# Reordering the first attention layer tile by tile, with one small early load

### What does this kernel compute?

```python
# x: (8, 256, 256).  Attention A: 16 heads of 16, 4 key/value heads, WINDOW = 128, SINK = 4
q, k, v = x @ Wq.T, x @ Wk.T, x @ Wv.T                  # grouped: 4 query heads share one k, v
att = q @ k.T / sqrt(16)
mask = (j <= i) & (j >= i - 127) | (j < 4) & (j <= i)
y = softmax(where(mask, att, -inf)) @ v
x = layernorm(x + y @ Wo.T)
# Part B: 16 heads of 128, rotary, causal; 4 experts of width 256, top 2
h = x + attention(layernorm(x) * w1 + b1)               # wq, wk, wv (256, 2048), wo (2048, 256)
x = layernorm(x + h + moe(layernorm(h) * w2 + b2))
```

### What does the change do?

- One early load (identity, a 128x128 causal mask, two strip columns) takes the place of the mask load and the identity load. The wide mask of tile 1 is computed from the causal one.
- The widened identity is copied before the keys.
- Queries are projected in four parts, tile by tile; tile 0's go to VectorE and tile 1's to ScalarE. Tile 0's maxima are computed before tile 1's queries.
- Banks are assigned anew, and the order of PE's steps, and of ScalarE's casts and copies, is another. In VectorE's order tile 0's layernorm is no longer interrupted by tile 1's normalisation.

```diff
-CONSTS, NCONST = layout(("ident", P), ("mask_b", 3 * P), ("cos", T), ("sin", T), ("before", E * E))
-MASKS_A, NMASKS_A = layout(("mask_a", 3 * P), ("strip", 2))
+CONSTS, NCONST = layout(("ident", P), ("causal", P), ("strip", 2), ("mask_b1", 2 * P), ("cos", T), ("sin", T),
+                        ("before", E * E))
+NEARLY = CONSTS["strip"][1]
...
-        m_bank_a = [s_bank[0], s_bank[1], y_bank[0], y_bank[1], t_bank, o_bank, qk_bank, s_bank[0], s_bank[1], y_bank[0], t_bank,
-                    o_bank]
-        e_bank_a = [y_bank[1], qk_bank, s_bank[0], s_bank[1], y_bank[0], t_bank, y_bank[1], qk_bank, s_bank[0], s_bank[1], o_bank,
-                    y_bank[0]]
-        max_bank_a = [y_bank[1], o_bank]
-        token_bank_a, head_bank_a, y_bank_a = [t_bank, s_bank[0]], [y_bank[1], s_bank[1]], [qk_bank, y_bank[0]]
+        m_bank_a = [s_bank[0], s_bank[1], y_bank[0], y_bank[1], qk_bank, s_bank[0], s_bank[1], y_bank[0], qk_bank, s_bank[0],
+                    s_bank[1], y_bank[0]]
+        e_bank_a = [v_bank, t_bank, o_bank, y_bank[1], t_bank, y_bank[1], s_bank[0], s_bank[1], y_bank[0], o_bank, t_bank,
+                    y_bank[1]]
+        max_bank_a = [y_bank[1], y_bank[0]]
+        token_bank_a, head_bank_a, y_bank_a = [o_bank, s_bank[0]], [o_bank, s_bank[1]], [qk_bank, y_bank[0]]
...
-                act.dma_start(masks_a, masks_a_in).then_inc(masks_in, 16)
-                act.dma_start(ident, consts_in_[:, 0:P]).then_inc(ident_in, 16)
+                act.dma_start(consts[:, 0:NEARLY], consts_in_[:, 0:NEARLY]).then_inc(early_in, 16)
...
-                act.wait_ge(masks_in, 16)
+                act.wait_ge(early_in, 16)
+                act.activation(ident4.rearrange("p (i n) -> p i n", n=P), ident.unsqueeze(1).broadcast_to([P, GH, P]), ACT.Copy)\
+                   .then_inc(ident_done_a, 1)
                 act.wait_ge(k_proj_a, 1)
                 act.activation(k_a, y_bank[1][:, 0:T], ACT.Identity, bias=strip_col(1), scale=strip_col(0))\
                    .then_inc(k_done_a, 1)
                 for c in ACT_EARLY[0]:
                     split_high(c)
-                act.wait_ge(ident_in, 16)
-                act.activation(ident4.rearrange("p (i n) -> p i n", n=P), ident.unsqueeze(1).broadcast_to([P, GH, P]), ACT.Copy)\
-                   .then_inc(ident_done_a, 1)
-                act.wait_ge(q_proj_a, 2)
-                act.activation(q_half(1), q_psum(1), ACT.Copy, scale=strip_col(0)).then_inc(q_act_a, 1)
+                for i in range(GH // 2):
+                    act.wait_ge(q_proj_a, 2 + i + 1)
+                    act.activation(q_half(1, i), q_psum(1, i), ACT.Copy, scale=strip_col(0)).then_inc(q_act_a, 1)
...
                     split_high(c)
-                copy_ot(1)
                 act.wait_ge(cols_in, 16)
                 split_ht_high(0)
+                copy_ot(1)
                 copy_x1(0)
...
                 for n in range(LN_COUNT):
-                    if n == LN_COUNT - 1:
-                        normalise_a(1)
                     layernorms_a(0, n)
+                normalise_a(1)
                 split_ht(0)
...
+                def project_q_a(tile, i):
+                    for t in (2 * i, 2 * i + 1):
+                        for k in range(KC):
+                            at = tile * T + t % 2 * P
+                            ins = pe.matmul(q_bank_a[i][:, at:at + P], arena[:, wq_at(k, t):wq_at(k, t) + P],
+                                            xt_a[:, k, tokens(tile)], start=(k == 0), stop=(k == KC - 1), skip_group_check=True)
+                    ins.then_inc(q_proj_a, 1)
...
+                project_q_a(0, 0)
+                project_q_a(0, 1)
                 masks_of_maxima(range(0, 4))
                 scores_side_by_side(range(0, 4))
-                masks_of_maxima(range(4, 8))
-                scores_side_by_side(range(4, 8))
+                project_q_a(1, 0)
+                project_q_a(1, 1)
                 project_v_a(0)
                 project_v_a(1)
                 transpose_max(0)
+                masks_of_maxima(range(4, 8))
+                scores_side_by_side(range(4, 8))
+                add_masks(range(0, 4))
+                scores_less_max(range(0, 4))
                 masks_of_maxima(range(8, 12))
                 scores_side_by_side(range(8, 12))
-                add_masks(range(0, 4))
-                scores_less_max(range(0, 4))
                 add_masks((4, 5))
+                weigh_groups(0, 0, range(0, 4))
+                add_masks((6, 7))
                 transpose_max(1)
-                add_masks((6, 7))
+                transpose_to_tokens(0)
+                start_from_x(0)
                 scores_less_max(range(4, 8))
-                weigh_groups(0, 0, range(0, 4))
-                add_masks(range(8, 12))
-                transpose_to_tokens(0)
+                transpose_heads(0)
+                add_masks((8, 10, 9, 11))
                 scores_less_max(range(8, 12))
-                transpose_heads(0)
-                start_from_x(0)
-                weigh_groups(1, 0, (0, 1))
                 project_out_a(0)
-                weigh_groups(1, 0, (2, 3))
+                weigh_groups(1, 0, range(0, 4))
                 weigh_groups(1, 1, range(0, 4))
+                keep_warm(o_bank, T)
+                transpose_to_tokens(1)
+                transpose_x1(0)
                 start_from_x(1)
-                transpose_to_tokens(1)
-                keep_warm(o_bank, 2 * T)
                 transpose_heads(1)
-                transpose_x1(0)
                 project_out_a(1)
                 project_v(0, 0)
...
-ACT_EARLY, ACT_AT = [range(0, 2), range(2, 6), range(6, 11)], {3: (11,), 7: (12,), 11: (13,)}
-ACT_LATE = [range(14, 16), range(16, 18), range(18, 20), range(20, 21), range(21, 24)]
-OH0_AT, OT0_AT, SHIFT0_AT = 5, 8, 5
+ACT_EARLY, ACT_AT = [range(0, 4), range(4, 5), range(5, 9)], {3: (9, 10), 7: (11,), 11: (12, 13)}
+ACT_LATE = [range(14, 15), range(15, 18), range(18, 20), range(20, 21), range(21, 24)]
+OH0_AT, OT0_AT, SHIFT0_AT = 3, 4, 3
```

More of the change, by code:

```diff
@@ L76 @@
 ARENA_A, NARENA_A = layout(("w_a", NW_A), ("xt", KC * T), ("q", TT * 4 * P), ("k", T), ("v", TT * KVA * ROW_TILE),
-                           ("ot_heads", TT * 4 * P), ("o", TT * C), ("ot", TT * KC * P), ("masks", NMASKS_A),
+                           ("ot_heads", TT * 4 * P), ("o", TT * C), ("ot", TT * KC * P),
                            ("w_out", KC * C))
@@ L163, in layernorm_stage, with build @@
     ins.then_inc(done, 1)
-def build(nc, x, xt_in, w_a_in, masks_a_in, w_out_a, consts_in_, w_b, w_moe, cols_in_, rows_in_, be2_in_, out):
+def build(nc, x, xt_in, w_a_in, w_out_a, consts_in_, w_b, w_moe, cols_in_, rows_in_, be2_in_, out):
     with ExitStack() as ctx:
@@ L196, in build @@
         ot_a = in_arena(ARENA_A, "ot", "p (t k n) -> p t k n", t=TT, k=KC)
-        masks_a = in_arena(ARENA_A, "masks")
-        mask_a = masks_a[:, MASKS_A["mask_a"][0]:MASKS_A["mask_a"][1]]
         wo_a = in_arena(ARENA_A, "w_out", "p (k n) -> p k n", k=KC)
@@ L272, in build @@
         down_with = [[2, 2, 4, 4], [2, 2, 3]]
-        (k_in, q_in, masks_in, ident_in, x_in, wo_a_in, consts_in, cols_in, rows_in, moe_in, be2_in) = (sem(n) for n in (
-            "k_in", "q_in", "masks_in", "ident_in", "x_in", "wo_a_in", "consts_in", "cols_in", "rows_in", "moe_in", "be2_in"))
+        (k_in, q_in, early_in, x_in, wo_a_in, consts_in, cols_in, rows_in, moe_in, be2_in) = (sem(n) for n in (
+            "k_in", "q_in", "early_in", "x_in", "wo_a_in", "consts_in", "cols_in", "rows_in", "moe_in", "be2_in"))
         stage_in = [sem(f"stage_in{i}") for i in range(NSTAGE)]
@@ L317, in const @@
             return consts[:, a:b]
-        ident, mask_b = const("ident"), const("mask_b")
+        ident, causal = const("ident"), const("causal")
+        mask_b = [causal, const("mask_b1")]
         cos, sin = const("cos"), const("sin")
@@ L331, in strip_col, with q_half, q_psum @@
         def strip_col(i):
[L332 to L340, removed]
+            a = CONSTS["strip"][0] + i
+            return consts[:, a:a + 1]
+        def q_half(tile, i):
+            return q_a[:, tile, 2 * i:2 * i + 2, :].rearrange("p h n -> p (h n)")
+        def q_psum(tile, i):
+            return q_bank_a[i][:, tile * T:(tile + 1) * T]
         def wq_at(k, t):
@@ L346, in tokens @@
             return slice(tile * P, tile * P + P)
-        def keys(tile):
-            return slice(0, P) if tile == 0 else slice(P, 3 * P)
         def region(c):
@@ L384, in _ @@
                         sp.dma_start(cols[:, :], cols_in_).then_inc(cols_in, 16)
-                        sp.dma_start(consts[:, P:NCONST], consts_in_[:, P:NCONST]).then_inc(consts_in, 16)
+                        sp.dma_start(consts[:, NEARLY:NCONST], consts_in_[:, NEARLY:NCONST]).then_inc(consts_in, 16)
                 for c in range(O_AT + NSTAGE, O_AT + O_CH):
@@ L599, in _ @@
                 copy_v(0, 1)
+                for c in ACT_LATE[3]:
```

(69 more changed lines are left out.)

### What did one profiled run look like?

One profiled execution on the slowest core, in us unless ns is written; L12 is line 12 of the kernel. 1 busy time (PEld: TensorE's weight loads), 2 busy tenths in 40 slices (PEclk: granted clock), 3 DMA queues, 4 the chain that ended last, 5 costly groups with the idle time before them and its releaser, 6 DMA issues.

```text
span 144.2 us, 2982 instructions; the slowest of 8 cores (143.0 to 144.2 us)
## 1 busy us (share of the span) xinstructions
PE 133.3 (92%) x929; PEld 105.9 (73%) x929; DVE 95.3 (66%) x378; ACT 86.7 (60%) x254; POOL 77.0 (53%) x98
## 2 busy tenths in 40 slices
PE   5997999999999999998999999899999998999950
PEld 3465754433689999988989987678888887989940
DVE  1031993117763686989889898766986277687883
ACT  4049167874698212658457469877666378795640
POOL 3019999345797976898977978233543133020000
PEclk9999999999999888899999999999999999999997
DMA  3999799932567740000000001996000000000101
GB/s 103 215 266 317 202 281 269 303 116 73 122 177 162 174 101 0 5 0 0 2 5 0 2 0 17 280 276 234 0 5 2 0 0 5 2 0 0 36 7 36
DMA packets 6912, 13.68 MB, mean 95 GB/s; under 512 B 880, under 2 KB 1904, under 8 KB 6640
## 3 DMA queue, kind: packets, MB, share of 16 engines
q1 hardware_dynamic: 6464, 13.09, 32.7%
q10 hardware_dynamic: 432, 0.39, 1.2%
HBM read 13.22 MB, written 0.26 MB: 93 GB/s over the span
## 4 chain that ended last, share of the span: by engine, by line
PE 79%; DVE 6%; DMA 6%; ACT 4%; issue 3%; SPq 1%; POOL 0%; ACTq 0%; DVEq 0%
PE s_bank L1153 9%; DMA stage<-w_b_dram 6%; PE t_bank L1164 5%; PE qk_bank L120 4%; PE o_bank L1183 3%; PE y_bank L120 3%; PE y_bank L122 3%; PE y_bank L121 3%; PE qk_bank L121 3%; PE qk_bank L122 3%; PE v_bank L120 3%; PE v_bank L122 3%; PE v_bank L121 3%; PE v_bank L1061 3%; PE y_bank L1183 3%
## 5 line engine op out<-in xcount | busy, mean ns | idle before, releaser
L408 POOL TENSOR_TENSOR w_lo<-stage,w_hi 128x512 fp32r<-128x512 f32 x24 | 30.1, 1284 | 17.1 <-ACT w_hi L466 17.0
L537 ACT ACTIVATE pt_b<-t_bank 128x128 f32<-128x128 f32 (+1 forms) x32 | 10.5, 328 | 18.5 <-PE t_bank L1164 18.4
L422 POOL TENSOR_TENSOR arena<-arena,rows_b 128x256 f32<-128x256 f32 x16 | 9.9, 620 | 20.0 <-DVE rows_b L752 20.0
L514 ACT ACTIVATE arena<-arena,rows_b 128x128 f32<-128x128 f32 (+1 forms) x32 | 14.5, 454 | 6.2 <-DVE rows_b L746 6.0
L729 DVE SCALAR_TENSOR_TENSOR qk_ring<-qk_bank,cols,consts 128x256 f32<-128x256 f32 x32 | 13.3, 476 | 5.1 <-PE qk_bank L122 5.1
L433 POOL TENSOR_TENSOR rot<-qk_ring 128x384 f32<-128x384 f32 x16 | 16.2, 1013 | 0.0
L740 DVE CUSTOM_DVE_ANT_0 arena<-s_bank,consts 128x128 f32<-128x128 f32 (+1 forms) x32 | 11.3, 354 | 6.4 <-PE s_bank L1153 3.2
L415 POOL TENSOR_TENSOR w_lo<-stage,w_hi 128x256 fp32r<-128x256 f32 x16 | 11.7, 734 | 6.8 <-ACT w_hi L473 6.7
L466 ACT ACTIVATE w_hi<-stage 128x512 fp32r<-128x512 f32 x24 | 13.8, 627 | 2.1 <-DMA stage<-w_b_dram 2.0
L729 DVE SCALAR_TENSOR_TENSOR qk_ring<-v_bank,cols,consts 128x256 f32<-128x256 f32 x32 | 13.2, 475 | 0.0
L1164 PE MATMUL t_bank<-consts,arena 128*128 128x128 f32 x48 | 11.5, 294 | 1.1 <-ACT arena L521 0.5
(11 more groups left out here) (278 smaller groups left out, 393.3 us busy)
## 6 DMA issues: line engine op xcount, KB each, us to landing
stage<-w_b_dram SPq DMA_DIRECT2D x32, 256.0 KB, 4.5
arena<-w_moe_dram SPq DMA_DIRECT2D x2, 1024.0 KB, 10.6
qk_ring<-rows_dram SPq DMA_DIRECT2D x1, 640.0 KB, 4.7
consts<-consts_dram SPq DMA_DIRECT2D x1, 456.0 KB, 6.1
arena<-xt_dram SPq DMA_DIRECT2D x1, 256.0 KB, 3.4
arena<-w_a_dram SPq DMA_DIRECT2D x1, 256.0 KB, 5.5
xs<-x_dram SPq DMA_DIRECT2D x1, 256.0 KB, 5.1
arena<-w_out_a_dram SPq DMA_DIRECT2D x1, 256.0 KB, 5.3
```

The costliest lines, as they stand in the source:

```text
L408: pool.tensor_tensor(w_lo[:, region(c)], stage[c % NSTAGE][:, :], w_hi[:, region(c)].bitcast(F32), ALU.subtract).then_inc(w_lo_done, 1)
L514: act.activation(probs_b[:, i, 0:n], probs_b[:, i, 0:n], ACT.Exp, bias=neg_max_b[:, i:i + 1], scale=SCALE_B, accum_out=row_sum_b[:, i:i + ...
```

### How fast was the old version?

| what | value |
|---|---|
| median time | 145.93 us |
| the profiled execution: its time, its span on the slowest core | 146.07, 144.2 us |
| busy PE, DVE, ACT, POOL | 133.3, 95.3, 86.7, 77.0 us |
| 6.70 to 11.58 us: PE busy of 4.88 | 3.72 us |
| 11.58 to 33.47 us: PE busy of 21.89 | 21.66 us |
| 33.47 to 37.92 us: PE busy of 4.45 | 4.06 us |
| 37.92 to 60.00 us: PE busy of 22.08, granted clock | 22.08 us, 0.88 |
| 60.00 to 144.20 us: PE busy of 84.20, granted clock | 76.83 us, 0.99 |
| first load of masks, issued at 1.18 us: size, time to landing | 193.0 KB, 5.8 us |
| identity, issued at 1.66 us: size, time to landing | 64.0 KB, 8.1 us |

### Faster or slower?

Faster: a run takes 1.2% less time than it did.

The changed kernel takes 144.23 us (median of 4 runs, 144.12 to 144.35) beside 145.92 us of the kernel before on the same chip: ratio 0.9877, 95% interval 0.9864 to 0.9890, or 1.69 us less. In some executions, the kernel before included, some cores are held at a lower granted clock, mostly 0.82, and take up to 159 us; ratios and means leave these out.

What follows compares the result with a forecast made beforehand. PE was taken to bound the kernel between 11.58 and 33.47 us, so gains lay in the wait ahead (0.9 us) and the tail behind (1.2): 145.9 - 2.1 = 143.8 us, range 142.7 to 145.3.

Steps and rivals of the forecast that it cites:

- The sum: Whole kernel: value projection starts 2.1 us earlier and PE is busy throughout afterwards, so 145.9 - 2.1 = 143.8 us.
- Ahead of the masks: Before the first mask product: early identity and tile 0's queries first remove PE's idle 1.1 us; 0.9 us counted.
- new short waits: Attention A: tile 1's maxima and exponentials may use up some of the 1.1 us won, leaving 0.9.
- The warning that maxima 2.9 us earlier are not 2.9 us won: Start of attention A: first maxima move from 13.93 to near 11 us, but tile 1's queries, 1.9 us of PE, come later.
- The tail: From 33.47 us to value projection, 4.4 us: tile 0's layernorm and transposes leave the chain, 3.2 us remain; 1.2 us won.
- Nearly all to be kept: Behind value projection: GpSimd's low parts, just in time for the first rotation, end earlier as casts move forward; 2.1 us kept.

### Why was the prediction right, and where it was not?

The sum was near: 2.1 us forecast, 1.69 measured (144.23 us, inside 142.7 to 145.3). Its parts were not all as forecast, and that the sum is this near is in part luck: one part came in at half its size, and a gain of 0.4 to 0.7 us that no one had forecast stood in for the rest. The first chip below is that of the result; on the third the kernel before, the early identity alone and the full change ran side by side; the fourth had the kernels that differ only in padding. "Mean span" is the mean, over the eight cores and all undisturbed executions, of the time from a core's first to its last instruction. On the third chip it was 142.98 us before and 140.85 with the full change, 2.13 less, where the slowest core shows 1.9 less (145.31 to 143.43 us).

- **The main cause of the gain is that the identity is widened before PE needs it, not the order tile by tile.** The kernel before with only the small load and the early copy took 143.63 us beside 143.43 of the full change and 145.31 of the kernel before on the third chip; its mean span is 1.77 us shorter than before. About 0.5 of this is the place in memory (below), as its constants have the two new columns too, so the identity's piece is worth about 1.2. At the end of tile 1's weighing it and the full change were both 1.34 us ahead in the mean over the cores. PE no longer waits between the query projections and the first mask product (0.80 us on core 0, 1.12 in the profile of the first chip). By estimate it is the copy's place behind two casts that made this wait, as on core 0 the identity had landed at 9.7 us and the queries ended at 10.70; with the small load and the copy put back behind the two casts the first mask product still came at 10.76 us. The rest is that the queries start sooner, at 6.70 and 6.90 us against 7.02. The Trainium skill, in "Trainium Kernel Development and Optimization", section "Key Constraints", says that transfers issued by different engines interleave on the same 16 DMA engines; the sooner start beside a smaller load fits that, but by 0.1 to 0.3 us it is near the spread between runs, and was not isolated.
- **Ahead of the masks, 0.9 us forecast (1.1 of PE's waiting, less 0.2 of new short waits): the mechanism right, the size too small.** Measured 1.40 us on the first chip and 1.34 on the third, to the end of the weighing. Of this 0.29 and 0.12 are the sooner start of the queries, which the forecast had at nothing; from that start the stretch is 1.11 and 1.22 us shorter. The warning that maxima 2.9 us earlier are not 2.9 us won was right: tile 1's queries, 2.0 us of PE, came behind them. The new short waits that were subtracted did not come; one of 0.2 us for VectorE went away instead.
- **The order tile by tile won 0.2 us there, and was dangerous to get half.** From the start of the queries to the end of the weighing the full change takes 25.18 us and the kernel with the old order and the early identity 25.38. In the new order with tile 1's query projections put ahead of tile 0's masks, PE waited 1.6 us for tile 0's maxima and the kernel took 146.17 us. With only the identity's copy put behind two casts it took 146.69 us. In both part of the loss was a granted clock that fell behind the gap on some cores, in the second to 0.61 for 4.4 us on core 4.
- **The tail, 1.2 us forecast: this is the step that failed in size.** Tile 0's rows do leave the chain, as forecast, but tile 1's own steps, put at 3.2 us, take 4.16 to the start of the value projection (copy 0.60, transposes 0.67, normalisation 0.27 and 0.43, heads 0.45, copy 0.39, output projection 1.13, and hand-overs). To the end of the first value product the way went from 4.95 to 4.38 us, 0.57 won. With the tail's order put back the way was 4.94 us again. The time then was 143.63 us, ratio 0.9874 to before, against 0.9877 of the full change, so in the slowest core this piece is not measurable; the mean span was 1.76 us shorter than before, against 2.13 with the full change on another chip, so about 0.4 us of it reach the end.
- **"Nearly all to be kept": true as far as the first rotation, 1.88 us earlier in the mean on the third chip, in step with GpSimd's last low parts. That the time behind stays as it was, as the sum has it, was wrong.** Two unused columns in the constants move all later tensors by 32 bytes. In the kernel before, that alone makes a head's 24 projection products take 2.74 instead of 2.84 us on five of six cores, and the spans of six cores 0.5 us shorter; taken back in the changed kernel, the stretch behind the first value product was 0.41 us longer. This piece came in unseen. Against it the full change loses about 0.3 us behind the first value product: with the shift taken back it is 1.85 us ahead there and 1.55 at the end.
- The books, third chip, spans: 1.34 (to the end of the weighing) + 0.57 (tail) + 0.4 (place in memory) - 0.3 (lost later) = 2.0, measured 2.02. Where the 0.3 goes is only partly known: the lead shrinks by 0.09 us near 81 us and by 0.15 between 100 and 110 us in three kernels with the new order, and in neither place with the early identity alone. At the second place PE starts a head's scores 0.40 us behind the product before instead of 0.20, on all eight cores, though the products are the same and no wait of PE is listed. Core 0, the kernel with the early identity alone and then the full change:

```profile
105.22 0.27 PE L1080 MATMUL v_bank<-consts,xn 128*128 128x128 f32 x1
105.43 1.13 PE L1156 MATMUL s_bank<-rot 64*128 64x256 f32 x8
```

```profile
104.86 0.27 PE L1084 MATMUL v_bank<-consts,xn 128*128 128x128 f32 x1
105.27 1.13 PE L1159 MATMUL s_bank<-rot 64*128 64x256 f32 x8
```

Its cause was not tried and stays open.

### What carries over to other kernels?

When one engine is busy without a break behind a start-up gap, the gap is what can be won: find the last small thing that it waits for, and load and copy that first, before any reordering. Try each piece of a change alone on one chip; here a piece of a few lines gave all but 0.2 us of it in the slowest core, and about 0.5 us of that piece was the place in memory, which only a kernel with nothing but padding showed. A reordering that depends on filling each wait lost 2.7 us when one filler moved. Where pieces differ by less than the slowest core can show, compare the mean span of all cores. When a layout grows by a few columns, look whether the products of later stages change pace.

### What did the hardware show that was not expected?

- Products of 128x256 run at two paces at a granted clock of 1.00: 24 of them in 2.74 or 2.84 us. With the later tensors 32 bytes past a multiple of 64 it was 2.82 to 2.86 on all 16 cores looked at on the third and fourth chip; on a multiple of 64 it was 2.73 to 2.76 on most cores and 2.82 to 2.83 on some. Which of the moved tensors matters was not tried.
- A gap of 1.1 us before the first mask product left the clock at 1.00. A gap of 1.94 us in nearly the same place was followed by a granted clock of 0.61 over 4.4 busy microseconds, but one of 2.04 us on another core of the same execution by 1.00, and one of 1.63 us by 0.70. A wait of 1.6 us on all eight cores was followed by a fall on four and by 1.00 on four. So the length of the gap alone did not decide it.
- On the first chip the granted clock stayed at 0.81 for about ten microseconds with PE fully busy, in both kernels, and 24 products took 3.20 us, steadily 0.13 us apart, against 0.12 at 1.00. The Trainium skill, "TensorE: Matmul & The Clock Gate", section "Seeing it yourself", tells of a third state beside the two levels of 1.2 and 2.4 GHz: a current limit takes a whole die to 13/16 of the full clock, 1.95 GHz, when three cores of it run dense matrix products. The even steps and the record of 0.81 agree with that figure. In the profiles of the three other chips it was absent, but for cores 2 and 3 in one of them, held at 0.82 from start to end with 24 products in 3.20 us too, while cores 0 and 1 of the same die stood at 0.99 and 1.00; so here it was not the whole die, and the measurement decides. No run shows why only the first chip has it in this stretch.
